# Eight-core retention and mixture-of-experts kernel: zero fills split over two engines, x loaded in other pieces, the products on zeros dropped, the output norm added ahead of the last product

## The chip, the cores and the metric

The kernel runs on the 8 cores of one Trainium2 chip, every core with the same program and its own data. No core talks to another. The metric is the time of the slowest core in microseconds (us). Three runs of the kernel before took 158.69, 158.87 and 159.36 us, so the median is 158.87 us. About 0.5% (0.8 us) is what a measurement of this kernel can tell from no change.

## The reference

The input x is 2048 tokens of width 128, in float32. It is normed to `xn` and goes through two branches, whose outputs are added to x:

```python
xn = layernorm(x)
out = x + retention(xn) + moe(xn)

# retention: 2 layers, 16 heads of width 8; D[h, l, m] = gamma_h ** (l - m) for l >= m, else 0
for i in range(2):
    p = layer_norm(x, ln1) @ proj_w[i] + proj_b[i]            # q, k, v, xo
    scores = einsum('bhld,bhmd->bhlm', q, k) * D
    ret = einsum('bhlm,bhmd->bhld', scores, v) * silu(xo)
    x = x + ret @ reto_w[i] + reto_b[i]
    h = layer_norm(x, ln2)
    x = x + gelu(h @ ffn1_w[i] + ffn1_b[i]) @ ffn2_w[i] + ffn2_b[i]
return layer_norm(x, lnf)

# moe: 8 experts of width 256, the top 2 of each token weighted, and a shared expert of width 512
y = sum_e cw[:, e] * ((silu(xf @ w1[e].T + b1[e]) * (xf @ w3[e].T + b3[e])) @ w2[e].T + b2[e])
ys = (silu(xf @ sw1.T + sb1) * (xf @ sw3.T + sb3)) @ sw2.T + sb2
return y + ys
```

## The kernel before

Each core owns 256 tokens. As retention runs along the tokens, a core computes layer 0 for all 2048 of them, in four macro tiles of 512 (`t` = 0 to 3, taken in the order 0, 1, 3, 2; the own tokens are the second half of macro tile 3, called `LAST`). Layer 1 and the experts are computed for the own tokens alone. The experts are ten units `u` of width 256 (eight experts, and the shared one as two).

There is no scheduler at run time. Every engine has a list of named steps (`PE`, `ACT_STEPS`, `DVE`, `POOL`, `SP` at the head of the file), which a planner has put in an order, and it works them off in turn; semaphores make a step wait for what it reads and for the buffer it writes. The digits after the slash in `PE` are the PSUM banks of a product. A step that waits holds back all that stands behind it on its engine. The engines are TensorE (PE), VectorE (DVE), ScalarE (ACT), GpSimd (POOL) and SyncE (SP).

What happens to macro tile 0 at the start, by the names of the steps:

- `stats.0` (DVE) takes mean and variance of each token from `res[:, 0]`, where x has been loaded; `var.0` (POOL, two `pow` instructions) makes the inverse deviations; `norm.0` (DVE, four instructions) writes the normed rows; `spread.0.0` (PE) turns them, and its ACT step copies them to `rows_n` with gain and bias.
- `q.0.0`, `k.0.0`, `x.0.0`, `v.0.0` (PE) are the four projections. `turn_k.0.0`, `score`, `kv`, `pv`, `inter` are retention. `score`, `kv`, `pv` and `inter` consist of 32 small matmuls for each 256 tokens or for the macro tile. The heads are kept apart by zeros in `q_heads` and `v_heads`, two buffers each with two slots (one for even, one for odd places in the order of the macro tiles).
- `shift.t` (DVE) and `base.t` (ACT, four instructions) turn `res[:, t]` into `xn` in place, and `centre.t` (PE) turns that. Its copy `xT` is what the residual and the experts start from.
- `fold_ffn.0` (PE) and `centre_w.0` (DVE) prepare the biases and weights of the layer and need its second piece of weights.

`warm.0` to `warm.4` (PE) are five products on a tile of zeros that nobody reads. `fill.1` and `fill.2` (POOL) zero all of `q_heads` and of `v_heads` before the first macro tile. `x_bias` (POOL) adds the output biases to the own rows of x and writes them to `acc`; `base.3` waits for it, as it overwrites those rows.

At the end, `down.u` (PE and DVE) adds unit `u` to `acc`. `turn_r.3.4` turns the own tokens of the second layer for the output norm: PE, then squares on ACT, `var_eps` and `pow` on POOL, and on DVE two multiplications into `out_s` and the addition of `acc`. That DVE step stands after `down.9`, the last unit. The output is stored by one DMA from SP.

The lines that are concerned are L430 to L450 (loads on SP), L479 (store), L491 and L493 (fills), L512 (`var`), L565 to L567 (loads on ACT), L593 (`base`), L741 to L761 (`stats`, `norm`), L915 to L930 (`down`, `turn_r`), L953 (`warm`) and L1169 (`down` on PE).

## Time and profile before

| | us |
|---|---|
| time, median of 3 runs | 158.87 |
| time of the profiled execution | 158.59 |
| its span on the slowest core (core 7) | 156.8 |
| spans of the other cores | 153.3 to 155.0 |
| PE busy in the span of core 7 | 144.7 (92%) |
| DVE busy | 89.6 (57%) |
| ACT busy | 77.9 (50%) |
| POOL busy | 52.5 (33%) |

The span is from the first to the last instruction or transfer of a core; 1.8 us of the profiled execution lie around it. Busy time of PE is that of matmuls, whose ends are modelled. A float32 matmul has two records in the trace. PEclk is the TensorE clock granted in a stretch as a share of full speed.

### The profile page before, as it was taken

Reading aid. Unit: us, or ns where it says so; the run is one execution under the profiler, and the core shown is the slowest. Engines: PE = TensorE matmul, PEld = TensorE weight load, DVE = VectorE, ACT = ScalarE, POOL = GpSimd, SP = SyncE. Lnnn points to the kernel's source line nnn. Section 1 sums busy time; section 2 is a strip of 40 time slices with the busy share of each in tenths; the row PEclk is TensorE's granted clock in tenths of the full one; section 3 lists DMA queues with packets and bytes.
Section 4 is the critical chain, followed back from the end, with each engine's and each line's share of the span. In section 5 each row is a group of like instructions: output and inputs, shape, how many; then the busy total and the mean of one; then the engine's idle time right before and its main releaser. Section 6 shows DMA issues by size and latency. Waiting matters only on the chain.

```text
span 156.8 us, 5641 instructions; the slowest of 8 cores (153.3 to 156.8 us)
## 1 busy us (share of the span) xinstructions
PE 144.7 (92%) x2334; PEld 101.0 (64%) x2334; DVE 89.6 (57%) x236; ACT 77.9 (50%) x187; POOL 52.5 (33%) x66
## 2 busy tenths in 40 slices
PE   6919999997789899999999999999999999999990
PEld 2316766765648666557856555654658888999980
DVE  1889279397679451458891524062446947662263
ACT  0301498788632493256878312806375221468930
POOL 8995965011362330330704300170425510020020
PEclk9995799999999999999999999999999999999999
DMA  4999942331001030000000000000012234237001
GB/s 136 221 300 344 317 107 71 71 84 56 4 20 54 5 70 5 0 4 4 6 2 0 4 4 0 0 4 2 0 33 52 86 105 119 85 102 201 0 4 33
DMA packets 5369, 10.66 MB, mean 68 GB/s; under 512 B 856, under 2 KB 1760, under 8 KB 5344
## 3 DMA queue, kind: packets, MB, share of 16 engines
q1 hardware_dynamic: 5040, 9.96, 21.9%
q10 hardware_dynamic: 304, 0.34, 1.2%
q8 instruction: 19, 0.31, 0.9%
q14 instruction: 6, 0.05, 0.1%
HBM read 7.80 MB, written 0.13 MB: 51 GB/s over the span
## 4 chain that ended last, share of the span: by engine, by line
PE 79%; DMA 6%; issue 4%; DVE 4%; SPq 3%; ACT 3%; DVEq 0%
PE banks L1160 11%; PE banks L1132 11%; PE banks L1124 10%; PE banks L1169 6%; PE banks L1071 6%; PE banks L1092 5%; PE banks L1001 5%; PE banks L1018 5%; DMA res<-in_x 4%; PE banks L1106 3%; PE banks L1177 3%; PE banks L992 3%; PE banks L1116 2%; PE banks L1057 2%; PE banks L968 2%
## 5 line engine op out<-in xcount | busy, mean ns | idle before, releaser
L843 DVE TENSOR_TENSOR scores<-banks,decays_s 128x512 f32<-128x512 f32 x27 | 17.0, 683 | 11.4 <-PE banks L1071 11.4
L570 ACT ACTIVATE gelus<-banks,biases 128x512 f32<-128x512 f32 (+1 forms) x20 | 12.6, 645 | 18.5 <-PE banks L1124 18.4
L539 POOL TENSOR_TENSOR scores<-scores,decays_s 128x512 f32<-128x512 f32 x9 | 11.4, 1271 | 26.4 <-ACT scores L570 26.3
L1160 PE MATMUL banks<-xT,unit_s 128*128 128x256 f32 x80 | 20.0, 383 | 0.0
L1132 PE MATMUL banks<-gelus,layer_s 128*128 128x512 f32 (+1 forms) x40 | 19.3, 565 | 0.0
L520 POOL TENSOR_SCALAR var_eps<-square_sums 128x4 f32<-128x4 f32 (+1 forms) x10 | 2.0, 202 | 47.5 <-ACT banks L605 34.2
L1124 PE MATMUL banks<-rows_n,layer_s 128*128 128x512 f32 (+1 forms) x40 | 17.9, 558 | 0.0
L1160 PEld LDWEIGHTS banks<-xT,unit_s 128*128 128x128 f32 x80 | 14.7, 190 | 2.2 <-issue 0.5
L667 ACT ACTIVATE silus<-banks,small 128x256 f32<-128x256 f32 x20 | 9.2, 473 | 13.7 <-PE banks L1160 13.6
L1001 PE MATMUL banks<-rows_n,layer_s 128*128 128x512 f32 (+1 forms) x30 | 15.7, 632 | 0.0
L1071 PE MATMUL banks<-q_heads,kT 32*64 32x128 f32 x576 | 11.8, 279 | 2.5 <-issue 2.5
L1071 PEld LDWEIGHTS banks<-q_heads,kT 32*64 32x64 f32 x576 | 9.0, 130 | 7.6 <-issue 7.4
L908 DVE SCALAR_TENSOR_TENSOR hidden<-banks,small,silus 128x256 f32<-128x256 f32 x20 | 9.4, 479 | 6.7 <-ACT silus L667 6.7
L570 ACT ACT_TABLE_LOAD x8 | 10.3, 1283 | 4.6 <-DMA small<-in_small 4.5
L570 ACT ACTIVATE scores<-banks 128x512 f32<-128x512 f32 x9 | 5.3, 594 | 12.1 <-PE banks L1071 12.1
L1092 PEld LDWEIGHTS banks<-scores,v_heads 128*32 128x32 f32 x576 | 8.6, 110 | 3.8 <-issue 3.5
L1124 PEld LDWEIGHTS banks<-rows_n,layer_s 128*128 128x128 f32 x40 | 7.1, 190 | 6.1 <-issue 5.7
L1169 PE MATMUL banks<-unit_s,hidden 128*128 128x128 f32 x80 | 10.8, 278 | 0.0
L605 ACT ACTIVATE banks<-banks 128x128 f32<-128x128 f32 x34 | 9.0, 265 | 3.4 <-PE banks L1177 3.3
L1169 PEld LDWEIGHTS banks<-unit_s,hidden 128*128 128x128 f32 x80 | 10.0, 191 | 0.5 <-issue 0.2
L522 POOL TENSOR_TENSOR rstd<-var_eps,minus_half 128x4 f32<-128x4 f32 (+1 forms) x10 | 9.9, 992 | 0.8
L1092 PE MATMUL banks<-scores,v_heads 128*32 128x64 f32 x576 | 10.1, 221 | 0.1
(129 smaller groups left out, 253.4 us busy)
## 6 DMA issues: line engine op xcount, KB each, us to landing
unit_s<-in_units SPq DMA_DIRECT2D x10, 384.0 KB, 3.4
layer_s<-in_layer_w SPq DMA_DIRECT2D x2, 576.0 KB, 10.6
res<-in_x SPq DMA_DIRECT2D x4, 256.0 KB, 7.1
q_heads<-qT SPq DMA_DIRECT2D x16, 64.0 KB, 2.4
v_turned<-v_tok SPq DMA_DIRECT2D x8, 128.0 KB, 2.4
...
```

What stands on the lines that cost most here:

```text
L522: pool.tensor_tensor(rstd[:, t, w, 0, i], var_eps[:, t, w, 0, i], minus_half[:, 0, i], ALU.pow).then_inc(rstd_ready.sem, 1)
L539: pool.tensor_tensor(mine, mine, over(decays_s[:, QUADS - 1], 2 * SIDES), ALU.mult).then_inc(masked.sem, 1)
L570: return act.activation(to, source, func, **more).then_inc(made.done[made.bank(step, j)], 1)
L843: taken(step, r, dve.tensor_tensor(scores[:, score_slot(step), r], p, over(decays_s[:, r], 2 * SIDES), ALU.mult))
L908: taken(step, 0, dve.scalar_tensor_tensor(out=hidden[:, u % 2, k, :], in0=bank(step)[:, OWN:2 * OWN], scalar=col("b3")[:, b:b + 1], in1=si ...
L1001: done(pe.matmul(to[:, c], weight(kind, l), normed(("spread", t, w))[:, c], start=True, stop=True))
L1071: ins = pe.matmul(to, kT[quad(r), n, at], q_heads[quad(r), n, half * PAIR:(half + 1) * PAIR, at], start=True, stop=True, skip_group_check= ...
L1092: ins = pe.matmul(ret[quad(r), tokens(2 * g + i, a)], v_heads[:, n, a, 2 * g + i, r, j * QP:(j + 1) * QP], scores[:, slot, r, i * SIDES + ...
L1124: done(pe.matmul(to[:, c], weight("ffn1", l, f), normed(("spread", t, w))[:, c], start=True, stop=True))
L1132: done(pe.matmul(to, weight("ffn2", l, f), gelus[:, n, f, c], start=(f == 0), stop=(f == FFN - 1)))
L1160: ins = pe.matmul(to[:, n * OWN:(n + 1) * OWN], unit_s[:, u % UP_RING, a:a + P], xnT, start=True, stop=True)
L1169: ins = pe.matmul(tile_of(to, i), tile_of(hidden[:, u % 2, k], i), unit_s[:, u % UP_RING, (4 + k) * P:(5 + k) * P], start=(k == 0), stop=( ...
```

## The change

- The five `warm` products are gone.
- POOL fills only slot 0 of `q_heads` and of `v_heads`. ACT fills slot 1 of both (`fill.5`, `fill.4`) by copying zeros, as its first steps. Whoever uses slot 1 first waits for these.
- x of macro tile 0 comes in two halves: the first by SP, the second by ACT (with its own semaphore `s_x_half`). `load_x(2)` moves ahead of the decays and the second piece of weights on SP.
- The own rows of x are loaded once more, straight to `acc`, by a DMA from ACT. `x_bias` adds the biases there, and `base.3` no longer waits for it.
- `turn_r.3.4` on DVE adds the output norm to `acc` before the last unit. The last unit is split into `down.9` (own tokens 0 to 127) and `last` (128 to 255); each is one product, one addition into `out_s` and one store (the first by SP, the second by ACT).
- All lists are planned anew.

Of the lists, two lines are shown; what else they move stands in the listings below.

```diff
@@ -72,53 +72,53 @@
-    warm.0 warm.1 cbias/0 warm.2 warm.3 warm.4 spread.0.0/1 fold_ffn.0/2 q.0.0/3 k.0.0/4 v.0.0/5 spread.1.0/6 turn_k.0.0/0
+    cbias/0 spread.0.0/1 centre.0/2 q.0.0/3 k.0.0/4 x.0.0/5 v.0.0/6 turn_k.0.0/0 fold_ffn.0/1 spread.3.0/2 spread.1.0/3
...
@@ SP
-            load_x(0)
+            sp.dma_start(res[:, 0, 0:MT // 2], x[0, :, 0:MT // 2]).then_inc(s_x[0], 16)
             load_weights(0, 0)
             load_x(1)
             load_x(LAST)
+            load_x(2)
             sp.dma_start(decays_s[:], decays.rearrange("p (r n) -> p r n", r=QUADS)).then_inc(s_decays, 16)
             load_weights(0, 1)
-            load_x(2)
...
-            sp.wait_ge(out_ready.sem, out_ready.at(("turn_r", LAST, 4)))
-            sp.dma_start(out_v, out_s[:]).then_inc(s_stored, 16)
-            sp.wait_ge(s_stored, 16)
+            sp.wait_ge(out_ready.sem, out_ready.at(("down", UNITS - 1)))
+            sp.dma_start(out_v[:, 0], out_s[:, 0]).then_inc(s_stored, 16)
+            sp.wait_ge(s_stored, 16 * OWN_NT)
@@ POOL
-                        ins = pool.memset(q_heads[:], 0.0)
+                        ins = pool.memset(q_heads[:, 0], 0.0)
                     elif n == 2:
-                        ins = pool.memset(v_heads[:], 0.0)
+                        ins = pool.memset(v_heads[:, 0], 0.0)
...
-                    pool.tensor_tensor(acc[:], own, over(out_bias[:], OWN_NT), ALU.add).then_inc(x_biased.sem, 1)
+                    pool.wait_ge(s_own_x, 16)
+                    pool.tensor_tensor(acc[:], acc[:], over(out_bias[:], OWN_NT), ALU.add).then_inc(x_biased.sem, 1)
@@ ACT
+            act.dma_start(res[:, 0, MT // 2:], x[0, :, MT // 2:]).then_inc(s_x_half, 16)
             act.dma_start(small_s[0][:], small_1).then_inc(s_small[0], 16)
             act.dma_start(small_s[1][:], small_2).then_inc(s_small[1], 16)
+            act.dma_start(acc[:], x[LAST, :, MT - OWN:].rearrange("p (i n) -> p i n", n=P)).then_inc(s_own_x, 16)
             act.dma_start(b2_s[:], b2).then_inc(s_b2, 16)
...
+                if kind == "fill":
+                    act.wait_ge(s_zeros, 1)
+                    to = q_heads[:, 1] if step[1] == 4 else v_heads[:, 1].rearrange("p a i r n -> p (a i r) n")
+                    act.activation(to, over(zeros[:, 0:to.shape[2]], to.shape[1]), ACT.Copy).then_inc(second_filled.sem, 1)
...
-                    if t == LAST:
-                        act.wait_ge(x_biased.sem, x_biased.at(("x_bias",)))
...
+            act.wait_ge(out_ready.sem, out_ready.at(("last",)))
+            act.dma_start(out_v[:, 1], out_s[:, 1]).then_inc(s_stored, 16)
@@ DVE
+                        if (t, i) == (0, NT // 2):
+                            dve.wait_ge(s_x_half, 16)
                         ins = dve.bn_stats(stats[:, t, i], tile_of(res[:, t], i))
...
+                elif step == ("down", UNITS - 1) or kind == "last":
+                    i = 0 if kind == "down" else 1
+                    wait_made(dve, step)
+                    wait_sum(("down", UNITS - 1))
+                    dve.tensor_tensor(out_s[:, i], bank(step)[:, 0:P], acc[:, i], ALU.add).then_inc(out_ready.sem, 1)
...
-                    made.wait_taken(dve, ("down", UNITS - 1))
                     for i in range(OWN_NT):
...
-                    link(step, ins)
-                    dve.tensor_tensor(out_s[:], out_s[:], acc[:], ALU.add).then_inc(out_ready.sem, 1)
+                    taken(step, 0, ins)
+                    made.wait_taken(dve, step)
+                    wait_sum(step)
+                    dve.tensor_tensor(acc[:], out_s[:], acc[:], ALU.add).then_inc(out_summed.sem, 1)
@@ PE
-                    for i in range(OWN_NT):
+                    for i in range(OWN_NT) if u < UNITS - 1 else range(1) if kind == "down" else range(1, 2):
```

ScalarE's queue at the start of the program, before:

```order
L565 DMA small<-in_small 128x282
L566 DMA small<-in_small 128x368
L567 DMA b_s<-in_b 8x128
L570 ACT_TABLE_LOAD
L570 ACTIVATE rows_n<-banks,small 128x512
L570 ACTIVATE qT<-banks,small 128x512
L570 ACTIVATE kT<-banks,small 128x512
```

And the same place now (line numbers are those of the changed file; L576 is its L570, and L601 is `base.0`):

```order
L569 DMA res<-in_x 128x256
L570 DMA small<-in_small 128x282
L571 DMA small<-in_small 128x368
L572 DMA acc<-in_x 128x256
L573 DMA b_s<-in_b 8x128
L591 ACT_TABLE_LOAD
L591 ACTIVATE v_heads<-zeros 128x2048
L591 ACTIVATE q_heads<-zeros 128x2048
L601 ACTIVATE res<-res,base_shift,rstd 128x128 x4
L576 ACTIVATE rows_n<-banks,small 128x512
L576 ACTIVATE xT<-banks 128x512
L576 ACTIVATE qT<-banks,small 128x512
```

Two more DMA issues, two fills of 2048 elements and `base.0` now stand ahead of `spread.0.0` (the first write of `rows_n`); `base.0` was far behind it.

TensorE's queue at the start of the program, before (L953 is `warm`, L992 `spread`, L968 `fold_ffn`, L1001 `q`, `k` or `x`, L1009 `v`, L1035 `turn_k`):

```order
L953 MATMUL banks<-zeros 128x512 x2
L955 MATMUL banks<-small 128x4
L953 MATMUL banks<-zeros 128x512 x3
L992 MATMUL banks<-small,norm_tok 128x128 x4
L968 MATMUL banks<-small,layer_s 128x1 x4
L1001 MATMUL banks<-rows_n,layer_s 128x512 x2
L1009 MATMUL banks<-layer_s,rows_n 128x128 x4
L992 MATMUL banks<-small,norm_tok 128x128 x4
L1035 MATMUL banks<-small,kT 128x128 x4
```

And now (L987 is `cbias`, L1024 `spread`, L1013 `centre`, L1033 `q`, `k` or `x`, L1041 `v`, L1067 `turn_k`, L1000 `fold_ffn`, L1103 `score`):

```order
L987 MATMUL banks<-small 128x4
L1024 MATMUL banks<-small,norm_tok 128x128 x4
L1013 MATMUL banks<-small,res 128x128 x4
L1033 MATMUL banks<-rows_n,layer_s 128x512 x3
L1041 MATMUL banks<-layer_s,rows_n 128x128 x4
L1067 MATMUL banks<-small,kT 128x128 x4
L1000 MATMUL banks<-small,layer_s 128x1 x4
L1024 MATMUL banks<-small,norm_tok 128x128 x8
L1103 MATMUL banks<-q_heads,kT 64x128 x32
```

The products on zeros are gone, `centre.0` and `x.0.0` have moved to the front, and `fold_ffn.0` has moved behind the projections.

VectorE's queue at the end of the program, before (L864 is `ffn2`, L908 `up`, L917 and L920 `down`, L927 and L930 `turn_r.3.4`):

```order
L917 SCALAR_TENSOR_TENSOR acc<-banks,cw,acc 128x128 x2
L864 SCALAR_TENSOR_TENSOR res<-banks,centred_b,res 128x256
L908 SCALAR_TENSOR_TENSOR hidden<-banks,small,silus 128x256 x4
L920 TENSOR_TENSOR acc<-banks,acc 128x256 x2
L927 SCALAR_TENSOR_TENSOR out_s<-banks,rstd,small 128x128 x2
L930 TENSOR_TENSOR out_s<-out_s,acc 128x256
```

And now (L890 is `ffn2`, L934 `up`, L948 and L951 `down`, L957 and L962 `turn_r.3.4`, L940 `down.9` and `last`):

```order
L890 SCALAR_TENSOR_TENSOR res<-banks,centred_b,res 128x256
L934 SCALAR_TENSOR_TENSOR hidden<-banks,small,silus 128x256 x3
L948 SCALAR_TENSOR_TENSOR acc<-banks,cw,acc 128x128 x2
L957 SCALAR_TENSOR_TENSOR out_s<-banks,rstd,small 128x128 x2
L962 TENSOR_TENSOR acc<-out_s,acc 128x256
L934 SCALAR_TENSOR_TENSOR hidden<-banks,small,silus 128x256 x2
L951 TENSOR_TENSOR acc<-banks,acc 128x256
L940 TENSOR_TENSOR out_s<-banks,acc 128x128 x2
```

The three instructions of the output norm have moved ahead of the last two `up` steps, and one addition of 128 columns follows each half of the last product. On PE, `turn_r.3.4` now stands before `up.8.1`, and `up.9.0 up.9.1 down.8 down.9 last` are the last steps.

## Rows read from the trace of the kernel before

**Rows 1.** Cores: span of each and its mean granted clock.
```profile
core 4: 153.7 us, clock 0.978
...
core 7: 156.8 us, clock 0.978
```
**Rows 2.** The page of core 7: chain that ended last, shares of the span.
```profile
PE 79%; DMA 6%; issue 4%; DVE 4%; SPq 3%; ACT 3%; DVEq 0%
```
**Rows 3.** Timeline, core 7, start: start us, us, engine, line, operation [idle before].
```profile
1.44 3.37 PE L953 MATMUL banks<-zeros 128*128 128x512 f32 x4 [1.44 <-DVE zeros L932]
...
4.29 0.87 DVE L741 BATCH_NORM_STATS2 stats<-res 128x6 f32<-128x128 f32 x4 [2.91 <-DMA res<-in_x]
...
4.43 3.51 POOL L493 MEMSET v_heads<- 128x4096 f32 x1
...
4.52 1.28 ACT L570 ACT_TABLE_LOAD   x1 [4.52 <-DMA small<-in_small]
...
5.61 2.35 DVE L747 TENSOR_SCALAR var_eps<-mean_var 128x4 f32<-128x4 f32 x1
...
8.05 4.15 POOL L512 TENSOR_TENSOR rstd<-var_eps,minus_half 128x4 f32<-128x4 f32 x4
8.55 0.87 DVE L741 BATCH_NORM_STATS2 stats<-res 128x6 f32<-128x128 f32 x4 [0.58 <-DMA res<-in_x]
...
9.88 0.20 DVE L747 TENSOR_SCALAR var_eps<-mean_var 128x4 f32<-128x4 f32 x1
...
10.02 1.11 DVE L761 TENSOR_SCALAR norm_tok<-res,mean_var,rstd 128x128 f32<-128x128 f32 x4
...
11.19 1.12 PE L992 MATMUL banks<-small,norm_tok 128*128 128x128 f32 x4 [3.58 <-DVE norm_tok L761]
...
12.10 1.82 PE L968 MATMUL banks<-small,layer_s 128*128 128x1 f32 x8
...
12.34 0.78 ACT L570 ACTIVATE rows_n<-banks,small 128x512 f32<-128x512 f32 x1 [6.54 <-PE banks L992]
...
13.78 3.76 PE L1001 MATMUL banks<-rows_n,layer_s 128*128 128x512 f32 x4
```
**Rows 4.** Windows, core 7: PE, PEld, DVE, ACT, POOL busy, PEclk, DMA share, GB/s.
```profile
11.00:12.00 1.00, 0.81 (x4) 0.72 (x4) 0.97 (x6) 0.00 (x0) 1.00 (x2) 0.54 0.84 278
...
17.00:18.00 1.00, 1.00 (x5) 0.67 (x4) 0.00 (x0) 0.42 (x1) 1.00 (x2) 0.54 1.00 293
```
**Rows 5.** A window of core 0 at the same place.
```profile
12.00:16.00 4.00, 3.86 (x12) 2.31 (x13) 3.39 (x20) 1.41 (x2) 1.68 (x5) 0.64 0.98 325
```
**Rows 6.** Timeline of core 7: `norm` beside POOL's work, and one `base` step.
```profile
22.80 2.06 DVE L761 TENSOR_SCALAR norm_tok<-res,mean_var,rstd 128x128 f32<-128x128 f32 x4
...
27.98 1.66 ACT L593 ACTIVATE res<-res,base_shift,rstd 128x128 f32<-128x128 f32 x4
```
**Rows 7.** Groups of the page: busy us, mean ns of one, idle before.
```profile
L570 ACT ACTIVATE scores<-banks 128x512 f32<-128x512 f32 x9 | 5.3, 594 | 12.1 <-PE banks L1071 12.1
...
L605 ACT ACTIVATE banks<-banks 128x128 f32<-128x128 f32 x34 | 9.0, 265 | 3.4 <-PE banks L1177 3.3
```
**Rows 8.** Chain of core 0: start us, us, what.
```profile
3.05 9.05 DMA layer_s<-in_layer_w
```
**Rows 9.** Chain of core 7: a stall in the middle of a `score` step.
```profile
38.29 1.50 issue
```
**Rows 10.** Timeline of core 7, end of the program.
```profile
151.15 0.48 DVE L908 SCALAR_TENSOR_TENSOR hidden<-banks,small,silus 128x256 f32<-128x256 f32 x1 [0.20 <-ACT silus L667]
...
152.90 0.42 DVE L920 TENSOR_TENSOR acc<-banks,acc 128x256 f32<-128x256 f32 x1 [0.72 <-PE banks L1169]
153.43 0.61 DVE L927 SCALAR_TENSOR_TENSOR out_s<-banks,rstd,small 128x128 f32<-128x128 f32 x2
154.07 0.42 DVE L930 TENSOR_TENSOR out_s<-out_s,acc 128x256 f32<-128x256 f32 x1
154.52 0.40 SPq L479 DMA_DIRECT2D out<-out_s  x1
```

More of the change, by code:

```diff
@@ L92 @@
+    up.3.0/4 kv.3.1/50 up.2.1/2 fold_ffn.1/3 inter.3.1 down.2/1 reto.3.1/0 up.4.0/5 up.4.1/4 turn_r.3.3/2 down.3/3 down.4/6
+    up.5.1/1 spread.3.3/0 up.5.0/5 ffn1.3.1.0/2 ffn1.3.1.2/4 ffn1.3.1.1/3 up.6.1/6 ffn1.3.1.3/0 ffn2.3.1.0/1 down.5/5
+    up.6.0/2 ffn2.3.1.1 up.7.0/4 ffn2.3.1.2 down.6/3 ffn2.3.1.3 up.7.1/0 up.8.0/5 turn_r.3.4/6 up.8.1/2 down.7/4 up.9.0/3
+    up.9.1/1 down.8/0 down.9/5 last/2
 """
 ACT_STEPS = """
[L94 removed]
@@ L102 @@
 """
 DVE = """
-    stats.0 cbias stats.1 norm.0 stats.3 norm.1 stats.2 v.0.0 norm.3 turn_k.0.0 v.1.0 norm.2 v_turn.0.0 shift.3 score.0.0.0
-    v_turn.1.0 fold.1 kv.0.0 v.3.0 shift.0 fold_ffn.0 centre_w.0 score.0.0.1 turn_k.1.0 shift.2 shift.1 up.0.1 v_turn.3.0
-    fold_rows.1 score.1.0.0 turn_k.3.0 gated.0.0 score.1.0.1 reto.0.0 centre_w.1 score.3.0.0 kv.1.0 v.2.0 spread.0.2
-    turn_k.2.0 gated.1.0 v_turn.2.0 score.3.0.1 score.2.0.0 reto.1.0 ffn2.0.0.0 kv.2.0 kv.3.0 gate gated.3.0 spread.1.2
@@ L108 @@
-    up.0.0 choose reto.3.0 up.1.1 kvtok.0.1 up.1.0 fold_ffn.1 score.2.0.1 spread.3.2 acc kvs.0.1 gated.2.0 ffn2.1.0.0
-    reto.2.0 kvtok.0.0 spread.2.2 kvtok.1.1 ffn2.3.0.0 kvs.1.1 kvs.0.0 kvtok.1.0 kvtok.3.1 spread.3.1 ffn2.2.0.0 v_turn.3.1
-    kvtok.3.0 kvs.1.0 down.0 up.2.1 kvtok.2.0 score.3.1.1 kvtok.2.1 up.2.0 down.1 kvs.3.0 up.3.0 kvs.2.0 kvs.2.1 up.3.1
-    down.2 kv.3.1 down.3 gated.3.1 up.4.1 reto.3.1 up.4.0 up.5.1 up.5.0 down.4 up.6.1 spread.3.3 up.6.0 down.5 down.6 up.7.0
-    up.7.1 down.7 ffn2.3.1.0 up.8.1 up.8.0 up.9.1 up.9.0 down.8 down.9 turn_r.3.4
+    stats.0 norm.0 shift.0 cbias stats.1 stats.3 stats.2 norm.1 centre_w.0 norm.3 turn_k.0.0 norm.2 v.0.0 shift.2 fold_ffn.0
@@ L113 @@
+    ffn2.2.0.0 score.3.1.1 down.0 kvtok.2.0 kvtok.2.1 up.2.0 down.1 kvs.2.0 kvs.2.1 kv.3.1 up.3.0 up.2.1 fold_ffn.1
+    gated.3.1 up.3.1 down.2 reto.3.1 up.4.0 up.4.1 down.3 down.4 spread.3.3 up.5.1 up.5.0 down.5 up.6.1 up.6.0 up.7.0 down.6
+    ffn2.3.1.0 up.7.1 up.8.0 up.8.1 down.7 turn_r.3.4 up.9.0 up.9.1 down.8 down.9 last
 """
 POOL = """
-    fill.1 fill.0 fill.3 fill.2 var.0 var.1 tables x_bias var.3 q.0.0 var.2 q.1.0 score.0.0.0 score.0.0.1 q.3.0 score.1.0.0
-    score.1.0.1 score.3.0.0 turn_r.0.2 q.2.0 score.3.0.1 score.2.0.0 turn_r.1.2 turn_r.0.1 kvtok.0.1 turn_r.3.2 score.2.0.1
@@ L685, in taken, with wait_sum @@
                 ins.then_inc(made.done[made.bank(step, j)], 1)
+            def wait_sum(step):
+                last = before("dve", step, 1, ("acc", "down", "turn_r"))
+                if last[0] == "turn_r":
+                    dve.wait_ge(out_summed.sem, out_summed.at(last))
+                else:
+                    made.wait_taken(dve, last)
             def gate(step):
@@ L1161, in step_of @@
                     done(ins)
-                elif kind == "down":
-                    u = step[1]
+                elif kind in ("down", "last"):
+                    u = step[1] if kind == "down" else UNITS - 1
                     to = product(step)
```

86 lines of the change are left out of this document (49 added, 37 removed).

## The prediction

> **What bounds the kernel now.** I read the views in this order: the cores, the chain, the start and the end of the timeline, and windows of the granted clock. The slowest core, 7, needs 156.8 us, an ordinary one such as core 4 needs 153.7 [rows 1]; at the same clock, so the 3.1 us between them are waits. 79% of the chain is TensorE [rows 2]. It is busy nearly without a gap from `spread.0.0` at 11.19 us [rows 3] to the last product, which ends at 152.9 us [rows 10]. So the time is: when TensorE's real work begins, plus that work, plus the tail behind it. Busy shares of the other engines say little; what counts is who holds TensorE up before 11.19 us, and what follows 152.9 us.
>
> The start reads as a chain. `stats.0` begins at 4.29 us, when x is there. Its `var_eps` begins at 5.61 us and takes 2.35 us, where the same instruction takes 0.20 us at 9.88: it ends when POOL's second fill does (4.43 + 3.51 = 7.94 us). POOL's `pow` can't begin before 8.05 us either. Then `norm.0` stands on DVE behind `stats.1`, which waits for x of macro tile 1 until 8.55 us, and begins at 10.02 us [rows 3].
>
> **The start of TensorE's work.** POOL's fills halve: two of 3.51/2 = 1.76 us, with some 0.3 us of small ones ahead, from 0.7 us on: free at about 4.6 us. ACT's share lies on ACT. I leave the arrival of x at 4.29 us; the bounds are 0.4 us earlier (`small_1` no longer beside it) and 0.3 us later. Then `var_eps` at 5.61, both done at 5.85, first `pow` 4.15/4 = 1.04 us, to 6.9 us. `norm.0` no longer stands behind `stats.1`: 1.11 us, to 8.05 us [rows 3]. `spread.0.0` begins at 8.1 us, 3.1 us earlier. The upper bound of `norm.0` is 2.06 us, which the same four instructions took beside a POOL multiplication [rows 6]; here the second `pow` and `tables` run beside them. I take 1.11 us, since the row at 10.02 us also had `pow` beside it, and keep 0.95 us for the range.
>
> **The fills on ACT.** Five DMA issues from 0.7 us on, 0.4 us each [rows 10] and a little between them, last to some 3.2 us; then the table load of 1.28 us [rows 3], to 4.5 us. No row shows a fill of 2048 columns. From 128 to 512 columns ACT grows from 265 to 594 ns [rows 7], 0.86 ns a column; so 0.59 + 1536 x 0.86 ns = 1.91 us, as an estimate, and two take 3.8 us, to 8.3 us. The bounds are 2 x 1.6 us and 2 x 2.4 us (four times the 594 ns row). `base.0` behind them could begin at 8.2 us (`norm.0`, then `shift.0` of 0.15 us): the fills are just hidden, and every us more delays TensorE by as much.
> The Trainium skill, ScalarE: Activation LUTs, section Step-by-step: what each stage is for, states one element per cycle whatever the function, 0.833 ns each. By that the two fills would take some 3.5 us and the sum would not change.
>
> `base.0` takes 1.66 us [rows 6], to 9.95 us. Both `centre.0` on PE and the copy of `spread.0.0` on ACT (0.78 us) wait for that: TensorE idles from 9.2 to 9.95 us, turns 1.12 us, and starts `q.0.0` at 11.1 us, where it was 13.78 us [rows 3]. The 2.7 us aren't all gain, as `fold_ffn.0` (1.82 us at this clock) was done by then and now comes later.
>
> **The clock.** On core 7 the granted clock fell to 0.5 (that is 1.2 GHz of 2.4) at 11.1 us, when TensorE had idled for 3.58 us [rows 3], and rose again at 17.9 us: 0.54 in both end windows [rows 4]. The first two products on zeros took 3.37 us [rows 3], as long as the 3.76 us of `q.0.0` and `k.0.0` of the same size at the lower level: TensorE starts there. So on core 7 the products on zeros raised the clock and it was lost again before the real work. On core 0 the mean of 12 to 16 us is 0.64 [rows 5], some 3 us at the lower level: there a part of the rise was kept.
> The Trainium skill, TensorE: Matmul & The Clock Gate, section HAM oscillation, advises against such idle gaps, and its Part 1 says that the clock is low by default and sustained activity releases it. By that the products on zeros help only if nothing idle follows; core 7's rows agree, and core 0 speaks for a loss by this edit.
>
> Without them TensorE starts at the lower level. If it stays there as long after its dense work begins as on core 7 (6.7 us), then `q`, `k` and `x` of tile 0 run low, 3 x 1.88 = 5.6 us, to 16.8 us; `v.0.0` (0.9 us), `turn_k.0.0` (0.45), `fold_ffn.0` (0.9), `spread.3.0` and `spread.1.0` (0.45 each, all half of the low figures) end at 19.9 us. Before, TensorE stood at about 19.1 us behind `spread.1.0`, without `x.0.0`, `centre.0` and `spread.3.0`, 1.76 us at full clock. So 19.1 + 1.76 - 19.9 = 0.95 us gain. If it rises after some 3.4 us as on core 0, at 13.4 to 14.5 us, half of 2.3 to 3.4 us comes on top: 2.1 to 2.6 us. I take 1.8 us, between the two, and keep 0 (with `norm.0` at its bound) to 2.7 us.
>
> **Transfers.** x of tile 2 (256 KB) and the second copy of the own x (128 KB) go ahead of the second weights. These landed 9.05 us after their issue at 3.05 us [rows 8], so at 12.1 us; 384 KB at 290 to 325 GB/s [rows 4, 5] add 1.3 us: 13.4 us. On DVE `centre_w.0` waits for them, with `norm.3`, `turn_k.0.0`, `norm.2` and `v.0.0` queued behind. Before it stand three `stats` steps and `norm.1`, until about 14 us. So it is covered by 0.6 us, and `norm.3` behind it is not wanted by TensorE before 18 us: nothing. From there on I found no place in the new lists where TensorE must wait for a mask, a state or a turned copy for long; cost 0, bounds 1 us gained and 3 us lost.
>
> **The tail.** Behind the last product stand `acc` 0.42, `out_s` 0.61, `out_s` 0.42 us and the store at 154.52 [rows 10]: 1.6 us to the issue. Now one addition of 128 columns follows, at most 0.42 us, by half the columns about 0.25: 0.3 us to the issue. That is 1.3 us. Against it: `up.9.1` is followed only by `down.8` (0.89 us) before `down.9` needs it, while its silu and `hidden` (`hidden` 0.48 us [rows 10], the silu about the same) come behind the three instructions of the output norm on DVE. I expect a gap of 0.2 us (bounds 0 and 0.6). The store of half the bytes from each of two queues: 0. Tail gain 1.1 us, 0.7 to 1.4.
>
> **Sum.** 1.8 + 1.1 = 2.9 us. Against the profiled execution, 158.59 us (span 156.8 and 1.8 around it): 155.7 us. The median of the runs lies 0.3 us above it: 155.9 us. What a measurement can tell from no change is 0.5%, 0.8 us, so faster means under 158.1 us.
>
> **Rivals.**
> - *The clock stays low.* TensorE has only 1.1 us of work, a gap of 0.75 us, and again work; if the rise comes 3.4 us later than on core 7, half of this, 1.7 us, is lost, and the start loses 0.75 us instead of winning: 158.2, by the median 158.5 us. For it: core 7 stayed low over a busy `fold_ffn.0` [rows 3, 4]. Against it: what comes at 11.1 us is denser. 0.10.
> The Clock Gate page named above points the same way.
> - *The start gains nothing.* Fills on ACT at their upper bound (1 us more), `norm.0` at its own (0.95 us): only the tail is left, 157.5, by the median 157.8 us. 0.12.
> - *The slow core becomes an ordinary one.* Core 7's 3.1 us are stalls such as the 1.50 us at 38.29 us, in the middle of a step in which no semaphore is waited for (a second one of 0.98 us follows in the next `score` step) [rows 9]; core 4 has none. If the new order moves them off, core 4's 153.7 - 2.9 + 1.8 = 152.6, by the median 152.9 us. Against it: the three runs of before lie within 0.7 us, so some core has them each time. 0.13.
> - *Slower: more such stalls.* `score.0.0.0`, `score.0.0.1`, `kv.0.0` and `pv.0.0.0`, of 32 to 64 small matmuls each, now follow closely from about 20 us, when the loads have hardly ended (DMA share 1.00 at 17 us [rows 4]). If TensorE's instructions come late there, each costs up to 1.5 us [rows 9]. From three on (4.5 us) they outweigh 2.9 + 0.8 us: 160.5 us. For it: the stalls sit in steps of this kind. Against it: the two came when the loads were long done. 0.09.
> - The forecast has the rest, 0.56, with a range of its own of 154.6 to 157.3 us.
>
> **How the numbers follow.** Faster: 0.56 + 0.13 + most of 0.12 = 0.80. Within 0.5%: 0.10 and the rest of 0.12 = 0.11. Slower 0.09. The range reaches to the fast rival and to the clock's: 152.7 to 158.6 us, leaving out the slower case and the edges.
>
> **What would show it.** Right: `var_eps` of tile 0 at 0.2 us; `spread.0.0` near 8.1 us and `q.0.0` near 11.1 us; the granted clock back at 1.00 between 13.4 and 17 us; the store's issue 0.3 us behind the last product; ordinary cores at 151 us. Wrong: a fill on ACT over 2.2 us, `base.0` later than 8.6 us, `norm.0` at 2 us, PEclk of 0.5 beyond 18 us, new "issue" or DVE waits of TensorE between 20 and 50 us, or a gap of over 0.6 us ahead of `down.9`.

## The result, and the profile after

The changed kernel takes 159.32 us (median of 20 runs) against 158.76 us for the kernel before in the same runs. The ratio of the two is 1.0105, 95% interval 1.0079 to 1.013: about 1% slower. The forecast was 155.9 us, 1.8% faster. In some runs of every kernel the cores of one die show a lower granted clock and need longer; the ratios, and the spans given as medians below, are of the other runs, while the traces of stall_filled and warm_q_first are of such slower ones.

The profiled execution of the changed kernel, cores (span, mean granted clock):

```profile
core 0: 155.8 us, clock 0.978
...
core 4: 156.7 us, clock 0.978
...
core 7: 157.3 us, clock 0.978
```

The spans are 155.7 to 157.3 us; before, they were 153.3 to 156.8 us, and an ordinary core needed 153.7 us [rows 1]. So it isn't one slow core: seven cores are 1.5 to 3.7 us longer, and only core 7, the slow one of before, by as little as 0.5 us. The page of the changed kernel, its slowest core, chain of waits and one group:

```profile
PE 84%; DMA 6%; ACT 4%; ACTq 1%; issue 1%; SPq 1%; DVE 0%
...
L1103 PE MATMUL banks<-q_heads,kT 32*64 32x128 f32 x576 | 12.1, 294 | 5.8 <-DMA q_heads<-qT 5.6
```

The DVE, SP and "issue" shares of before [rows 2] have nearly gone from the chain, as the change meant. But the group of the `score` products has 5.6 us of idle time ahead of it, all behind one releaser. Core 4 shows where (timeline; start, duration, and in brackets the idle time and what ended it):

```profile
8.34 0.59 PE L987 MATMUL banks<-small 128*128 128x4 f32 x2 [8.34 <-DMA small<-in_small]
8.78 1.09 PE L1024 MATMUL banks<-small,norm_tok 128*128 128x128 f32 x4
9.82 1.12 PE L1013 MATMUL banks<-small,res 128*128 128x128 f32 x4
10.84 4.93 PE L1033 MATMUL banks<-rows_n,layer_s 128*128 128x512 f32 x6
...
13.70 2.42 SPq L468 DMA_DIRECT2D q_heads<-qT  x4
...
17.82 1.06 PE L1024 MATMUL banks<-small,norm_tok 128*128 128x128 f32 x8
...
24.03 1.37 PE L1103 MATMUL banks<-q_heads,kT 32*64 32x128 f32 x40 [5.14 <-DMA q_heads<-qT]
```

(The view ends inside the last step.) `spread.0.0` (L1024) starts at 8.78 us and `q.0.0` (L1033) at 10.84 us, on this core 2.5 and 3.0 us earlier than in before, where they stood much as on core 7 [rows 3]. From there TensorE works without a gap to the end of `spread.1.0`, 18.9 us. Then `score.0.0.0` (L1103) waits 5.14 us for the four transfers of `q.0.0` into `q_heads`. In before it started at 24.43 us on the same core, practically the same time, but with no wait, since `q.1.0`, `v.1.0`, `x.1.0` and `k.1.0`, now all behind it, stood ahead of it and filled the time. The chain of before's core 4 (start, duration, what; L1001 is `x.1.0` and `k.1.0`, L1071 `score.0.0.0`):

```profile
22.78 1.72 PE banks L1001 x4
24.49 1.14 PE banks L1071 x62
```

The chains of waits on core 4 and on core 6 give the transfer its own line; the windows of core 4 (PE, PEld, DVE, ACT, POOL busy, PEclk, DMA share, GB/s) give its surroundings:

```profile
15.52 8.37 DMA q_heads<-qT
```

```profile
15.33 8.67 DMA q_heads<-qT
24.13 2.01 PE banks L1103 x64
```

```profile
20.00:22.00 2.00, 0.00 (x0) 0.00 (x0) 1.26 (x6) 1.18 (x3) 0.00 (x0) 0.98 0.61 234
22.00:24.00 2.00, 0.00 (x0) 0.01 (x1) 0.00 (x0) 0.00 (x0) 0.00 (x0) 0.50 0.70 164
...
26.00:28.00 2.00, 2.00 (x9) 0.86 (x4) 1.87 (x4) 0.60 (x1) 1.19 (x1) 0.50 0.00 0
28.00:30.00 2.00, 2.00 (x31) 1.24 (x37) 1.97 (x4) 1.68 (x3) 1.24 (x2) 0.81 0.02 6
30.00:32.00 2.00, 2.00 (x130) 1.78 (x112) 1.96 (x4) 2.00 (x6) 0.74 (x1) 1.00 0.30 110
```

The last of the four 64 KB transfers lands 7.1 to 8.7 us after its issue on the eight cores, while the DMA engines are busy with weights. In before the last of the same four was issued 1.6 to 3.7 us later than now, and landed after 2.3 to 5.7 us. And the idle time has an after-effect: the granted clock goes to 0.50 (1.2 GHz) during it and is back at 1.00 only at about 28.8 us. The first `score` took 2.01 us instead of 1.2. All eight cores of the changed kernel show 0.81 as the mean of 18 to 36 us; in before seven of the eight show 0.99 to 1.00 there.

The bill on core 4 has three terms. TensorE's real work starts 2.5 us earlier (at 8.78 instead of 11.27 us). The wait costs 5.1 us. The low clock from 24.03 to about 28.8 us costs half of that time, 2.4 us. Together they make 5.0 us more, and the last product ends at 154.33 instead of 149.83 us, 4.5 us later; the 0.5 us between the two sums were not followed up. Behind the last product there are 2.4 instead of 3.9 us, 1.5 us less. The span grows by 3.0 us, from 153.7 to 156.7 us.

### The profile page after: what moved, and what is told of

Read it like the earlier page. It is cut to its first block, busy times and chain, and to the rows that moved or that the text cites. A ratio compares the mean times of both kernels' runs of the same rounds, so it can differ in the third digit from the quotient of the medians.

```text
span 157.3 us, 5630 instructions; the slowest of 8 cores (155.7 to 157.3 us)
## 1 busy us (share of the span) xinstructions
PE 140.2 (89%) x2324; PEld 99.2 (63%) x2324; DVE 88.3 (56%) x237; ACT 81.3 (52%) x189; POOL 49.9 (32%) x66
## 4 chain that ended last, share of the span: by engine, by line
PE 84%; DMA 6%; ACT 4%; ACTq 1%; issue 1%; SPq 1%; DVE 0%
PE banks L1192 12%; PE banks L1164 11%; PE banks L1156 10%; PE banks L1033 8%; PE banks L1103 7%; PE banks L1124 6%; PE banks L1202 6%; DMA q_heads<-qT 6%; PE banks L1050 5%; PE banks L1138 3%; PE banks L1210 3%; PE banks L1148 3%; PE banks L1089 2%; PE banks L1041 2%; PE banks L1024 2%; PE banks L1013 2%
## 5 line engine op out<-in xcount | busy, mean ns | idle before, releaser
L544 POOL TENSOR_TENSOR scores<-scores,decays_s 128x512 f32<-128x512 f32 x9 | 11.5, 1275 | 32.0 <-ACT scores L576 32.0
L1103 PE MATMUL banks<-q_heads,kT 32*64 32x128 f32 x576 | 12.1, 294 | 5.8 <-DMA q_heads<-qT 5.6
L1033 PE MATMUL banks<-rows_n,layer_s 128*128 128x512 f32 (+1 forms) x30 | 16.1, 654 | 0.0
L1192 PEld LDWEIGHTS banks<-xT,unit_s 128*128 128x128 f32 x80 | 14.2, 190 | 2.8 <-issue 1.3
L1103 PEld LDWEIGHTS banks<-q_heads,kT 32*64 32x64 f32 x576 | 9.5, 139 | 9.1 <-issue 8.7
L576 ACT ACTIVATE scores<-banks 128x512 f32<-128x512 f32 x9 | 5.4, 596 | 18.8 <-PE banks L1103 18.8
L576 ACT ACTIVATE gelus<-banks,biases 128x512 f32<-128x512 f32 (+1 forms) x20 | 12.0, 642 | 3.2 <-PE banks L1156 2.8
L934 DVE SCALAR_TENSOR_TENSOR hidden<-banks,small,silus 128x256 f32<-128x256 f32 x20 | 9.4, 481 | 6.8 <-ACT silus L678 6.8
L538 POOL TENSOR_TENSOR q_decayed<-qT,small 128x512 f32<-128x512 f32 (+1 forms) x5 | 6.5, 1297 | 11.1 <-ACT qT L576 6.7
```

What stands on the lines that cost most here:

```text
L544: pool.tensor_tensor(mine, mine, over(decays_s[:, QUADS - 1], 2 * SIDES), ALU.mult).then_inc(masked.sem, 1)
L576: return act.activation(to, source, func, **more).then_inc(made.done[made.bank(step, j)], 1)
L934: taken(step, 0, dve.scalar_tensor_tensor(out=hidden[:, u % 2, k, :], in0=bank(step)[:, OWN:2 * OWN], scalar=col("b3")[:, b:b + 1], in1=si ...
L1033: done(pe.matmul(to[:, c], weight(kind, l), normed(("spread", t, w))[:, c], start=True, stop=True))
L1103: ins = pe.matmul(to, kT[quad(r), n, at], q_heads[quad(r), n, half * PAIR:(half + 1) * PAIR, at], start=True, stop=True, skip_group_check= ...
L1192: ins = pe.matmul(to[:, n * OWN:(n + 1) * OWN], unit_s[:, u % UP_RING, a:a + P], xnT, start=True, stop=True)
```

## The experiments

Ratios are to the kernel before on the same chip, with 95% intervals. "Median core" is the median over runs of the middle of the eight spans, which isolates an ordinary core from the slowest one. Code is cut where "..." stands.

### The transfer: its issue, its engine, its cover

**q_first.** All of the change; SP issues `small_3` and the layer-1 weights' first piece, then the transfers of `q.0.0`, and only then the last weights and the three units.

```
-            load_unit(0)
             sp.dma_start(small_s[2][:], small_3).then_inc(s_small[2], 16)
             load_weights(1, 0)
-            load_unit(1)
-            load_weights(1, 1)
-            load_unit(2)
             for step in ORDER_OF["sp"]:
+                if step == ("v", 0, 0):
+                    load_weights(1, 1)
+                    load_unit(0)
+                    load_unit(1)
+                    load_unit(2)
```

> The changed kernel, with the transfers of q_heads for tile 0 issued on SP ahead of the first three units and the second piece of layer 1's weights (these follow them). Theory 'queue': TensorE waited 3.8 to 5.6 us at score.0.0.0 only because these transfers stood behind the loads, and then lost some 3.3 us at the lower clock. They now land before 18 us, the wait is under 0.5 us, PEclk stays at 1.00 over 20 to 36 us, and the time falls by 5 to 9 us against the changed kernel, to 150.5 to 154 us. Rival 'order': the new lists make TensorE wait elsewhere; then the wait only moves on (a mask, a state, v_turned, the late weights) and the time falls by under 2 us, to 157.5 us or more.

Measured: 156.88 us, ratio 0.9939 (0.9889 to 0.9989), so 1.6% better than the changed kernel and just better than before. The last transfer lands 1.9 to 2.5 us after its issue (on the seven cores whose traces tell it), and the wait for `q_heads` is gone. Core 4:

```profile
20.04 1.20 PE L1104 MATMUL banks<-q_heads,kT 32*64 32x128 f32 x64 [0.74 <-ACT rows_n L577]
...
25.16 0.35 PE L1090 MATMUL banks<-v_tok,k_tok 64*32 64x32 f32 x31
27.31 0.43 PE L1090 MATMUL banks<-v_tok,k_tok 64*32 64x32 f32 x33 [1.80 <-issue]
```

`score.0.0.0` starts 4 us earlier. But 1.8 us are lost in the middle of `kv.0.0`, at a stop in which no semaphore is waited for, and `pv.0.0.0` behind it takes 1.94 us, at the lower clock, instead of 1.10. The stop takes the place of the wait (below).

**q_by_act.** The same four transfers issued by ScalarE right behind the copy of `q.0.0`, all loads as in the change: another queue, the same load on the engines.

```
+                    if step == ("q", 0, 0):
...
+                        for j in range(QH):
+                            act.dma_start(q_heads[j::QH, n, j, c], qT[j::QH, n, c]).then_inc(q_heads_ready[n].sem, 16)
```

> The changed kernel, with these four transfers issued by ScalarE, whose queue has no loads left at that time; all loads stay where they are. Theory 'queue': they overtake the loads and land within 3 us of their issue (about 17 us), the time falls as in q_first less up to 2 us for the four issues on ScalarE, to 151.5 to 156 us. Rival 'bandwidth': the 16 DMA engines are full until 20 us whatever the queue, they land at 20 us or later, and the time stays within 1.5 us of the changed kernel, 158 to 160 us.

Measured: ratio 0.9991 (0.995 to 1.0032): the loss against before is gone, a gain isn't there. Chain of core 4:

```profile
15.39 6.82 DMA q_heads<-qT
...
22.34 2.02 PE banks L1109 x64
```

On the same core 4 the last transfer needs 8.37 us on SP's queue and 6.82 us on ScalarE's, though ScalarE's queue has nothing else on it by then (over the cores 7.1 to 8.7 against 6.3 to 7.2 us). With the loads issued behind it, in q_first, it needs 1.9 to 2.5 us. So most of the time is the backlog of the engines, not the place in SP's queue. The Trainium skill, DMA: Bandwidth & Descriptors, section Issuing engines are not separate DMA queues, says that transfers of all issuing engines run on the same 16 DMA engines and interleave; these numbers agree.

**score_later.** Only the order is undone: `q.1.0`, `spread.2.0` and `k.1.0` stand ahead of `score.0.0.0` again.

```
-    score.0.0.0/4502 q.1.0/3 spread.2.0/6 k.1.0/1 score.0.0.1/4253 ...
+    q.1.0/3 spread.2.0/6 k.1.0/1 score.0.0.0/4502 score.0.0.1/4253 ...
```

The lists of ScalarE and GpSimd are changed in the same way.

> The whole change, and one thing undone in the order only: q.1.0, spread.2.0 and k.1.0 stand ahead of score.0.0.0 again (on TensorE, ScalarE and GpSimd). Theory A (the wait for the transfers of q.0.0 was placed ahead of work that could have covered it): two products and a turn, some 2.3 us at full clock, come into the gap before about 24 us, so the idle time ahead of score.0.0.0 falls from about 5.5 to about 3 us, less clock is lost behind it, and the time falls by 2.5 to 3.5 us against the changed kernel: ratio to before 0.99 to 0.995. Rival (the gap ahead of score.0.0.0 is only where slack shows, and the next link of the chain, score.0.0.1 or kv.0.0, is late all the same): ratio stays at 1.005 to 1.01. Where issue stops come back in the small products, up to 1.5 us of the gain are lost: 1.00.

Measured: ratio 0.9997 (0.9943 to 1.0051). The whole 1% is taken back by moving three steps. Core 5, timeline and one window:

```profile
23.02 1.20 PE L1103 MATMUL banks<-q_heads,kT 32*64 32x128 f32 x64 [0.38 <-DMA q_heads<-qT]
25.75 1.20 PE L1103 MATMUL banks<-q_heads,kT 32*64 32x128 f32 x64 [1.53 <-DVE scores L869]
```

```profile
24.00:28.00 4.00, 2.47 (x146) 2.07 (x133) 3.70 (x7) 3.15 (x8) 1.62 (x3) 1.00 0.18 60
```

The transfer lands when it did in the changed kernel, now with 0.38 us of waiting, and on five of the eight cores the clock doesn't fall at all. It isn't a 2% gain because the second `score` now stands directly behind the first and waits 1.53 us until DVE has taken the first one's banks: the new list had put `q.1.0` and `k.1.0` between them for that.

**both_orders.** Both mends together.

> The whole change with both mends: the transfers of q.0.0 are issued ahead of w11 and the three units (q_first), and q.1.0, spread.2.0 and k.1.0 stand ahead of score.0.0.0 (score_later). Theory A (the wait for q_heads was the lost gain, and each mend leaves a part: q_first waits 0.7 to 0.8 us for rows_n, score_later still has q_heads at about 22.5 us): products run on to about 22 us with no gap, score.0.0.0 at 21.5 to 22.5 us with k.1.0 behind it already, kv.0.0 at 25 to 26 us, ordinary cores 1 us below before: ratio 0.985 to 0.993. Rival (with no wait left, TensorE's stops inside steps of small matmuls come instead, as in q_first): a stop of 1 to 2 us before 32 us on most cores, ratio 0.994 to 1.00.

Measured: ratio 1.0077 (1.0033 to 1.012), worse than q_first and no better than score_later; the theory fell. `q.1.0`, ahead of `score.0.0.0`, waits for x's normed rows of tile 1 (1.19 us), the second `score` for DVE (1.53 us), and the stop of `q_first` is there too (1.1 to 2.6 us on five cores). The two mends don't add.

**stall_filled.** Six products on zeros ahead of `score.0.0.0`: they keep TensorE busy over the wait.

```
-    score.0.0.0/4502 q.1.0/3 spread.2.0/6 ...
+    warm.0 warm.1 warm.2 warm.3 warm.4 warm.5 score.0.0.0/4502 q.1.0/3 spread.2.0/6 ...
```

> The changed kernel, with six products on zeros (0.86 us each at full clock) ahead of score.0.0.0, where TensorE waited 3.8 to 5.6 us. They do nothing but keep it busy. If the fall of the clock behind the wait is a cost of its own, PEclk stays near 1.00 over 20 to 36 us where it was 0.79 (3.4 us lost), and the time falls by 2 to 3.4 us, to about 156.5 us. If the wait alone costs, it stays at 159.3 us or rises by up to 1 us.

Measured: ratio 1.0191 (1.0096 to 1.0287). Core 0, with a mean granted clock of 1.00:

```profile
18.67 5.32 PE L985 MATMUL banks<-zeros 128*128 128x512 f32 x12
23.92 1.21 PE L1103 MATMUL banks<-q_heads,kT 32*64 32x128 f32 x64
```

The `score` is at full clock (1.21 against 2.01 us), and the last product of core 0 ends at 153.23 us, where it ended at 153.45 us in the changed kernel: what the clock had cost is saved and lost again. On this core that was 2.9 us (half of 22.76 to 28.5 us). 1.2 us of it go because the six products outlast the wait, so that the `score` starts at 23.92 instead of 22.76 us, and 0.9 us go in a stop without a semaphore at 54.6 us. Such stops show at 54 to 60 us on all eight cores, 0.8 to 2.0 us. So the idle time really cost the clock, but filling it doesn't give the time back.

**loads_later.** `q_first`, with the units' loads only behind the transfers of `q.1.0` and `v.1.0`.

> As q_first, but the first three units (1.15 MB) are issued by SP only after the transfers of tile 1, so that little is loaded between 18 and 25 us. In q_first TensorE stopped for 1.2 to 2.0 us in the middle of the kv.0.0 step, where no semaphore is waited for, and then fell to the lower clock for 3.4 us. Theory 'instructions late': its instructions are fetched by the same 16 DMA engines and come late while the loads run; without loads the stop is under 0.3 us, PEclk stays at 1.00 over 20 to 36 us on most cores, and the time falls by 2 to 3.5 us against q_first, to about 154 us. Rival 'dense steps': the stop comes from many small matmuls in a row, whatever the loads; it stays and the time is within 0.8 us of q_first's 156.9 us.

Measured: ratio 1.0013 (0.9958 to 1.0069), though its median core has 152.9 us (before: 153.9) and its fastest 150.9 (152.3). The slowest core, 155.5 us (155.1), takes it all. The stop of q_first in `kv.0.0` is gone on all eight cores, as the first theory said, but six of its cores stop in the same `score` step at 37 to 39 us, for 0.73 to 2.34 us.

### The edits without the new order

**old_order** and **old_order_2.** All edits, but the lists of before (without the products on zeros, with the fills on ACT at the head, and with the steps that the edits themselves need added or moved); the second also has before's order of loads and a tail in which `turn_r.3.4` comes ahead of `up.9`.

> All edits of the change (fills split, own x by its own transfer, x in halves, no products on zeros, output norm early, last unit split), with the lists of the kernel before; only the steps that the edits themselves need are added or moved. Theory 'queue': score.0.0.0 stands behind more products here, so q_heads is there when it comes; no wait over 1 us, and the edits are worth 1 to 3 us against before: 155.9 to 157.8 us. Rival 'edits': the edits themselves cost (fills on ScalarE, the lower clock without the products on zeros), and the time is 158.5 us or more.

> All edits with the lists of before and now also with before's order of loads (x of tile 2 behind the second weights); the end as in tail_only. In old_order fold_ffn.0 waited 1.8 to 2.5 us for the second weights, and everything behind it. Theory 'load order': that wait was the cost there; it falls under 0.7 us, proj starts at 13 to 14 us, and the time is 156.5 to 158 us. Rival 'edits': the edits at the start cost by themselves (small_1 late, lower clock), and it stays at 160 us or more.

Measured: 1.0237 (1.0155 to 1.032) and 1.0173 (1.006 to 1.0286). In the old lists `norm.0` stands behind `stats.1`, which waits for the next x, and `fold_ffn.0` ahead of `q.0.0`, for weights that are not there. Core 4 of old_order_2:

```profile
9.98 1.11 PE L1024 MATMUL banks<-small,norm_tok 128*128 128x128 f32 x4 [3.99 <-DVE norm_tok L784]
12.49 1.87 PE L1000 MATMUL banks<-small,layer_s 128*128 128x1 f32 x8 [1.39 <-DMA layer_s<-in_layer_w]
```

So `q.0.0` starts at 14.2 us here, where it was 13.9 us on the same core of before, and at 14.1 to 15.6 us on the others. Without a new order the edits gain nothing at the start.

**tail_only.** Before with the tail's edits and order alone.

> The kernel before with the end of the changed one alone: output norm added to acc early, last unit split in two products, additions and stores; the lists are changed behind up.8.1 only, so that turn_r.3.4 comes before up.9. The prediction's tail step says 1.1 us less. Expected: 0.9 to 1.4 us less than before, 157.2 us where before is at 158.3. Rival: the second store or a gap ahead of the last unit eats it; within 0.4 us of before.

Measured: ratio 0.9976 (0.9932 to 1.0021); median core 153.1 against 153.9 us, slowest 154.7 against 155.1. The spans show 0.4 to 0.8 us, the ratio can't tell it from nothing.

### The products on zeros and the start

**no_warm.** Before without its five products on zeros (`warm.0` to `warm.4`).

> The kernel before without its five products on zeros, all else kept. If they only helped on the cores that kept the clock (0, 1 and 3 in the trace of before), the slowest core loses nothing: within 0.6 us of before. If the clock rises later without them, all cores run low until about 18 us, each as the seven-us stretch of core 7, and the time is 0.3 to 1.7 us above before.

Measured: ratio 1.0133 (1.0059 to 1.0207). The start loses only where before had kept a part of the clock's rise: on core 0 `kv.0.0` starts at 28.3 us (before 26.4), on core 3 at 28.5 us (26.7). On core 4, as on most, it had been lost anyway: `q.0.0` starts at 13.76 us (before 13.87) and takes 3.54 us (3.76), and `kv.0.0` starts at 27.0 us (27.6). On the mean of the eight cores `kv.0.0` is 0.3 us later and the last product 1.2 us. So most of the loss comes behind the start: in the window 36 to 50 us TensorE is busy for 12.5 us on the mean of the eight cores, in before for 13.3.

**warm_kept**, **warm_q_first** and **warm_loads_later.** The change, `q_first` and `loads_later`, with these five products kept around `cbias`.

> The whole change, but the five products on zeros stand around cbias again. Theory A (the clock of the first 6 us is worth about what no_warm lost, 1 to 2 us, but here it goes into the wait for q_heads, which ends at about 24 us whatever comes ahead): spread.0.0 at 8 to 9 us, q.0.0 to v.0.0 at the full clock for part of them, score.0.0.0 at about 24 us as in the changed kernel, ratio unchanged at 1.005 to 1.015. Rival (the products on zeros give a higher clock later too): ratio 0.995 to 1.00.

> q_first with the five products on zeros kept as before. Without the wait for q_heads the clock of the start reaches the end. Theory A: spread.0.0 at 8 to 9 us and the products behind it at the full clock from the beginning; 1 to 2 us less than q_first, which had 0.9939: ratio 0.982 to 0.988, about 155.5 us. Rival (what is behind the start, the masks, rows and loads of score.0.0.0 and kv.0.0 and the issue stops, sets the time by then): ratio as q_first, 0.99 to 0.996.

> loads_later (the units' loads only behind the transfers of macro tile 1) with the five products on zeros kept as before. loads_later had the shortest spans of an ordinary core (median core 153.1 against 154.0) and a wide spread between cores. Theory A: 1 to 2 us less by the clock of the start: median core 151 to 152, ratio 0.985 to 0.995. Rival: the start gains nothing that lasts, ratio 1.00.

Measured: 1.0147 (1.0067 to 1.0226), 1.0047 (0.9987 to 1.0108), 1.0106 (1.0037 to 1.0175). The second is slower than its twin without the products; the third looks so, but the intervals overlap; the first is no faster than the changed kernel. `warm.2` to `warm.4` stand behind `cbias`, which now waits for `small_1` on most cores, until 8.1 us at the latest, and so `spread.0.0` starts at 10.2 to 13.8 us on 17 of the 24 cores instead of 7.2 to 9.5. Core 3 of warm_q_first:

```profile
6.18 4.83 PE L986 MATMUL banks<-zeros 128*128 128x512 f32 x6
10.84 0.60 PE L1025 MATMUL banks<-small,norm_tok 128*128 128x128 f32 x4
```

`spread.0.0` is at full clock (0.60 against 1.09 us), but 3 us later than in q_first. In the new order they gained nothing in any of the three.

**both_small_first.** both_orders, with `small_1` issued ahead of x's second half on ScalarE's queue.

```
-            act.dma_start(res[:, 0, MT // 2:], x[0, :, MT // 2:]).then_inc(s_x_half, 16)
             act.dma_start(small_s[0][:], small_1).then_inc(s_small[0], 16)
+            act.dma_start(res[:, 0, MT // 2:], x[0, :, MT // 2:]).then_inc(s_x_half, 16)
```

> both_orders, and small_1 issued ahead of the second half of x's first rows on ScalarE's queue. Theory A (small_1, which now lands at up to 8.5 us, delays cbias and so spread.0.0 on some cores, 8.8 against 7.3 us on core 4 of the changed kernel): spread.0.0 at 7.3 us on all cores, but x's second half up to 0.3 us later; the slowest core 0.5 to 1 us shorter: ratio 0.005 below both_orders. Rival (base.0 on ScalarE decides when centre.0 and q.0.0 begin, spread.0.0 is hidden behind it): no difference, within 0.003 of both_orders.

Measured: ratio 1.0262 (1.0186 to 1.0339). Core 4, ScalarE's issues and DVE's first steps:

```profile
0.73 0.39 ACTq L570 DMA_DIRECT2D small<-in_small  x1
...
1.16 0.45 ACTq L571 DMA_DIRECT2D res<-in_x  x1
...
3.92 0.48 DVE L765 BATCH_NORM_STATS2 stats<-res 128x6 f32<-128x128 f32 x2 [2.54 <-DMA res<-in_x]
...
7.37 0.49 DVE L765 BATCH_NORM_STATS2 stats<-res 128x6 f32<-128x128 f32 x2 [2.96 <-DMA res<-in_x]
```

The half of x was issued 0.4 us later than on core 4 of both_orders and landed 4.0 us later: 6.2 us after its issue instead of 2.6. Both theories had missed this; by the two ratios the order of these two issues is worth 1.8%.

### The stops without a semaphore

In `q_first` seven of eight cores stop in `kv.0.0` with exactly 33 of the 64 matmul records left, at times from 24.9 to 27.7 us. In `warm_q_first`, whose stream has ten records more at its head, each core that stops there stops with 43 left. `loads_later` and `warm_loads_later` stop in a `score` step with 9 and 19 left. And before and no_warm, which has ten records less, timeline of core 7 and of core 4:

```profile
39.79 0.70 PE L1071 MATMUL banks<-q_heads,kT 32*64 32x128 f32 x32 [1.50 <-issue]
...
43.80 0.91 PE L1071 MATMUL banks<-q_heads,kT 32*64 32x128 f32 x39 [0.98 <-issue]
```

```profile
39.37 0.66 PE L1071 MATMUL banks<-q_heads,kT 32*64 32x128 f32 x22 [1.54 <-issue]
...
43.35 0.69 PE L1071 MATMUL banks<-q_heads,kT 32*64 32x128 f32 x29 [0.79 <-issue]
```

32 and 39 left against 22 and 29. The first of these is the stall of [rows 9]. The next run said the number beforehand.

**boundary_moved.** `q_first` with `warm.0 warm.1` ahead of `cbias`: four matmul records more.

> q_first with the first two of the five products on zeros kept, ahead of cbias. They end at about 5 us, before the first real product, and add four matmul records to the head of TensorE's stream. Theory S (the stops without a semaphore stand at fixed places of TensorE's instruction stream, where its instructions come late): in q_first the stop in kv.0.0 had 33 of 64 records behind it, in warm_q_first, with ten records more ahead, 43; so here 37 of 64 stand behind the stop, on every core that stops there. Rival T (a stop comes at a time, or by what the other engines and the DMA do just then): the count differs from core to core or stays at 33. Time: as q_first, ratio 0.99 to 1.00, since the length of the stop doesn't hang on the four records; where the clock of the start is raised by them, up to 0.5% less.

Measured: core 3 (and six others, 0.46 to 2.82 us; core 4 doesn't stop):

```profile
24.24 0.34 PE L1090 MATMUL banks<-v_tok,k_tok 64*32 64x32 f32 x27
25.85 0.53 PE L1090 MATMUL banks<-v_tok,k_tok 64*32 64x32 f32 x37 [1.28 <-issue]
```

37 left on all seven. Ratio 1.0018 (0.996 to 1.0077). The place is fixed in TensorE's instruction stream; only the length differs from core to core and run to run. Between the two stops of before's core 7 lie 32 + 64 + 4 + 25 = 125 matmul records and as many weight loads, 250 instructions. The Trainium skill, Runtime: NRT & Kernel Launch, section Instruction fetch mechanics, says that an engine's instructions come in blocks of 256, fetched by a DMA queue of their own, and that crossing to a new block is mostly hidden.

The traces bear this out. The page of q_first lists such a queue (packets, MB, share of the engines):

```profile
q8 instruction: 19, 0.31, 0.8%
```

Each of its packets has 16,384 bytes. Their times stand in the traces, and all 120 stops of over 0.3 us inside a step up to 60 us, over all runs, end 1.2 to 1.6 us after such a packet has landed: in q_first 1.33 to 1.55 us on the seven cores, in boundary_moved 1.34 to 1.58 us on the seven, in before's core 7 1.33 and 1.52 us. Between 20 and 60 us a packet comes every 3.2 to 5.0 us in q_first and boundary_moved, so this isn't chance. On core 4 of q_first TensorE comes to the place at 25.51 us, the packet lands at 25.95 us, and the products go on at 27.31 us. On core 6, which doesn't stop, the packet lands at 25.89 us and TensorE reaches `kv.0.0` only at 27.54 us. So the stops are waits for instructions, and their length is how far the packet is behind TensorE. Most crossings are hidden: of the 18 or 19 packets of a core only a few have a stop behind them. In the changed kernel no stop of over 0.3 us shows up to 60 us, as the 5 us of waiting lets the instructions get ahead: on core 4 the packet lands at 26.82 us and TensorE reaches `kv.0.0` at 30.81 us. What sets the time at which a packet is fetched stays open.

## Why the prediction was wrong

- **The start: right in size.** `var_eps` 0.17 us (said 0.2), `spread.0.0` 7.2 to 7.4 us on four cores and 8.3 to 9.5 us on the other four (8.1), `q.0.0` 10.7 to 11.5 us (11.1). A fill on ACT took 1.91 and 1.90 us (1.91 said), `base.0` started at 8.22 us and took 1.64 us. Missed: `small_1`, now behind x's half, lands as late as 8.3 us on core 4 and 9.0 us on core 7, so that `cbias` held `spread.0.0` there. `spread.1.0` ends at 18.5 to 20.9 us; put into the prediction's own sum in place of its 19.9 us, that is a gain of 1.6 us on the mean of the cores (1.8 said).
- **The clock: right for the first rise, wrong for what followed.** It rose at about 15.1 us on core 4, between 13.6 and 16.0 us on all (13.4 to 17 said): the six records of `q`, `k` and `x` took 4.93 us, the first ones 1.06 us each and the last 0.59, and `v.0.0` behind them 1.05 us, as products do at the full clock. The 3.4 us that the prediction used for core 0 and for its rival stood in no row; by [rows 5] the lower level there lasts 2.9 us. The rival of the low clock named the first gap; the one that mattered lay at 20 us.
- **Transfers: the step that failed.** It said: "From there on I found no place in the new lists where TensorE must wait for a mask, a state or a turned copy for long; cost 0, bounds 1 us gained and 3 us lost." There was one: `score.0.0.0` directly behind `spread.1.0`. It cost 5.1 us and 2.4 us of clock. What failed was that the transfer had no duration in the sum. A figure was at hand: loads issued into the same backlog took 9.05 us [rows 8]. By it, issued at 13.7 to 15.5 us, the transfers land at 22.8 to 24.6 us, and TensorE, done at 18.9 us, waits some 5 us. The same transfers in before would have said too little, 2.3 to 5.7 us, since they were issued later. score_later and q_first show from two sides that this place is the cause of the loss. They don't show that it was all that stood between the change and the forecast: with the wait mended q_first is 0.6% faster than before, not 1.8%, and seven of its cores lose 1.2 to 3.1 us in the stop of `kv.0.0`.
- **The tail: right.** The gap ahead of `down.9` was 0.28 us (0.2 said), the second store is issued 0.36 us behind the last product (0.3), and the time behind that product fell by 1.5 us (1.3 said), 1.2 us net of the gap (1.1 said). Core 4:

```profile
153.20 1.13 PE L1202 MATMUL banks<-unit_s,hidden 128*128 128x128 f32 x8 [0.28 <-DVE hidden L934]
153.92 0.29 DVE L940 TENSOR_TENSOR out_s<-banks,acc 128x128 f32<-128x128 f32 x1 [0.54 <-PE banks L1202]
...
154.37 0.29 DVE L940 TENSOR_TENSOR out_s<-banks,acc 128x128 f32<-128x128 f32 x1 [0.15 <-PE banks L1202]
154.69 0.37 ACTq L683 DMA_DIRECT2D out<-out_s  x1
```

- **The rivals.** "Slower: more such stalls" had the side right and the mechanism wrong: no such stop of over 0.3 us shows in the changed kernel before 60 us. It describes q_first, where the wait is mended. "The slow core becomes an ordinary one" came true in part, the cores lie 1.6 us apart instead of 3.5, but at the level of the slow one.

Open: when the instructions of a block are asked for, and what no_warm's 1.3% consist of beyond the stops and the later start of cores 0 and 3.
